# Expert 1's low weight parts are subtracted between the rests of tile 0's and tile 1's tokens

**Profiler page.** One profiled execution on the slowest core, in us unless ns is written; L12 is line 12 of the kernel. 1 busy time (PEld: TensorE's weight loads), 2 busy tenths in 40 slices (PEclk: granted clock), 3 DMA queues, 4 the chain that ended last, 5 costly groups with the idle time before them and its releaser, 6 DMA issues. The chain is left out here.

```text
span 1123.2 us, 16264 instructions
## 1 busy us (share of the span) xinstructions
PE 903.3 (80%) x5148; PEld 719.4 (64%) x5149; DVE 673.1 (60%) x1099; ACT 446.1 (40%) x827; POOL 589.4 (52%) x481
## 2 busy tenths in 40 slices
PE   5777767899969999779997789726189999998770
PEld 2344345577856667665776657726189999997770
DVE  5198789886888867976878433285034444442243
ACT  2555754457654476543555112231023333332220
POOL 2158785766666676657776132018653356535105
PEclk9889777999969999988999689858589999999795
DMA  9450021000170000530003000047413333112104
GB/s 320 165 189 1 2 112 38 8 8 1 49 254 1 15 1 2 200 101 8 8 1 125 27 7 8 20 159 238 102 36 115 119 114 114 37 37 78 48 26 148
DMA packets 48955, 85.45 MB, mean 76 GB/s; under 512 B 6292, under 2 KB 38696, under 8 KB 46856
## 3 DMA queue, kind: packets, MB, share of 16 engines
q1 hardware_dynamic: 43032, 65.77, 17.2%
q0 software_dynamic: 5872, 19.02, 5.5%
HBM read 65.64 MB, written 14.55 MB: 71 GB/s over the span
## 5 line engine op out<-in xcount | busy, mean ns | idle before, releaser
L413 POOL TENSOR_TENSOR u<-dtx,b_all 128x512 f32<-128x512 f32 x256 | 324.9, 1281 | 175.9 <-DVE h L662 171.6
L662 DVE TENSOR_TENSOR_SCAN h<-da,u 128x512 f32<-128x512 f32 x256 | 307.3, 1214 | 54.9 <-ACT da L497 33.1
L497 ACT ACTIVATE da<-dt_,a_neg 128x512 f32<-128x512 f32 x256 | 174.4, 690 | 105.1 <-DVE h L662 104.4
L785 PEld LDWEIGHTS ysum<-ident,h 128*128 128x128 f32 x1024 | 129.5, 152 | 93.4 <-DVE h L662 44.3
L785 PE MATMUL ysum<-ident,h 128*128 128x128 f32 x1024 | 157.6, 294 | 31.2 <-DVE h L662 24.7
L1412 DVE TENSOR_TENSOR hid<-act_,ps_u 128x352 f32<-128x352 f32 x78 | 40.5, 521 | 122.1 <-ACT act_ L1263 90.9
L965 PE MATMUL pv<-pT,ctx_n 128*128 128x128 f32 (+1 forms) x832 | 104.6, 276 | 1.4 <-DVE x_all L722 1.3
L965 PEld LDWEIGHTS pv<-pT,ctx_n 128*128 128x128 f32 (+1 forms) x832 | 98.4, 192 | 6.5 <-DVE x_all L722 3.2
L936 PE MATMUL pa<-ctx_t,xnT_a 128*128 128x401 f32 (+1 forms) x256 | 94.2, 502 | 3.8 <-DVE sim L645 1.9
L1263 ACT ACTIVATE act_<-ps_g 128x352 f32<-128x352 f32 x78 | 36.2, 465 | 139.3 <-PE ps_u L1523 93.8
L1547 PE MATMUL ps_y<-w_hi,hidT_hi 128*128 x234 | 67.0, 286 | 13.8 <-issue 11.3
(11 more groups left out here) (215 smaller groups left out, 1769.1 us busy)
## 6 DMA issues: line engine op xcount, KB each, us to landing
b_all<-b_dram SPq DMA_DIRECT2D x16, 1024.0 KB, 4.6
ctx_t<-in_ctxT SPq DMA_DIRECT2D x4, 1601.0 KB
ctx_n<-in_ctx SPq DMA_DIRECT2D x4, 1536.0 KB
ffn_sorted<-yg SPq DMA_DIRECT2D x1, 4992.0 KB, 22.6
ffn_sorted<-y_sb SPq DMA_DIRECT2D x39, 128.0 KB
tok_in<-tok SPq DMA_DIRECT2D x35, 128.0 KB
mask<-in_mask SPq DMA_DIRECT2D x16, 200.1 KB, 2.4
w_raw<-in_w1T SPq DMA_DIRECT2D x4, 704.0 KB
```

Of the source, the lines that this page charges most:

```text
L413: nc.gpsimd.tensor_tensor(u[:, i % 2, :], dtx[:, j % 2, :], b_all[:, n, :], ALU.mult).then_inc(u_ok, 1)
L497: nc.scalar.activation(da[i % DS][:], dt_[:, j % 2, :], ACT.Exp, scale=a_neg[:, j, n:n + 1]).then_inc(da_ok, 1)
L662: nc.vector.tensor_tensor_scan(h[:, i % HS, :], da[i % DS][:], u[:, i % 2, :], 0.0, ALU.mult, ALU.add).then_inc(scan_ok, 1)
L785: last = nc.tensor.matmul(ysum[:, t * P:(t + 1) * P], h[:, i % HS, t * P:(t + 1) * P], ident[:], is_transpose=True, start=n == 0 and t == ...
```

**Starting point.**

- median of 3 runs: 1125.84 us (1123.97 to 1127.27)
- profiled execution, its own time: 1125.0 us
- span of the profile: 1123.2 us
- PE busy: 903.3 us (80%)
- PE weight loads busy: 719.4 us (64%)
- DVE busy: 673.1 us (60%)
- ACT busy: 446.1 us (40%)
- POOL busy: 589.4 us (52%)

**Task.**

```python
def _L0_ffn_ref(x, Wg, W1, W2, W3):         # D = 256, H = 704, E = 8, 2048 tokens
    xt = x.reshape(B * S, D)
    scores = xt @ Wg.T
    topk_scores, topk_idx = jax.lax.top_k(scores, 2)
    gate = jax.nn.silu(jnp.einsum('td,ehd->teh', xt, W1))
    up = jnp.einsum('td,ehd->teh', xt, W2)
    y = jnp.einsum('teh,edh->ted', gate * up, W3)
    onehot = jax.nn.one_hot(topk_idx, E, dtype=x.dtype)
    w = jnp.einsum('tke,tk->te', onehot, topk_scores)
    out = jnp.einsum('te,ted->td', w, y)
```

**Change tried.** VectorE's call `split_rest(1)`, two subtractions over 128x2816 and 128x1536 elements, is moved from behind `multiply(0, 0)` to between the rests of the tokens of tile 0 and tile 1. Nothing else is changed.

```diff
                 split_rest(0)
                 rest_of_tokens(0, 0)
+                split_rest(1)
                 rest_of_tokens(1, 1)
                 multiply(0, 0)
-                split_rest(1)
 
                 def pair(i):
                     for k in range(2):
```

**Predicted.** The standstill until 813.47 us, set by GpSimd's 39 gathers, and gapless TensorE from 840 us were taken as bounds; minus 0.4 us at most directly, plus or minus 1.5 us in the gathers' end, gave 1125.3 us, range 1119.5 to 1131.

**Outcome.** The kernel needs nearly the same time, 0.25% more.

The changed kernel takes 1128.69 us (median of 18 runs, 1127.65 to 1130.9) against 1125.99 us for the kernel before (19 runs, 1123.97 to 1127.83). The ratio is 1.0025, with a 95% interval of 1.0018 to 1.0032: a small but clear loss of 2.7 us, in place of the gain of half a microsecond that was predicted. The time lies inside the predicted range of 1119.5 to 1131 us, and a change within 0.3% was the outcome given the best chance; the direction is the other one.

A forecast was written before the change was run, and what follows sets the result against it.

The forecast's parts named there:

- a change within 0.3%: Outcome for the whole kernel's time: chance 0.51, against 0.23 for faster and 0.26 for slower by over 0.3%.
- VectorE has room for the subtraction before its first product: VectorE, first tiles: the 4.75 us subtraction runs from 762.61 to near 767.4, without delaying the product at 768.04.
- tile 0's hidden rest then comes some 3 us earlier: VectorE, tile 0: the hidden values' rest, which waited for the subtraction until 775.5, can run near 772.7.
- The direct gain of 0.4 us: TensorE at 776.84: it idled only 0.43 us for tile 0's hidden rest; at most that is saved, probably not kept.
- the standstill ends with GpSimd's gathers: From about 786 us until 813.47: GpSimd's 39 gathers set the standstill's end, just behind the last one, issued at 810.73.
- their end hardly moves: End of GpSimd's 39 gathers: the move doesn't shorten them; plus or minus 1.5 us.
- a shift at 820 us arrives at the end: TensorE is busy without a gap from 840 us on, so whatever shift is there at 820 us reaches the end.
- that stretching only moves forward with the subtraction: GpSimd's gathers: one took 3.72 us instead of 0.96 while VectorE subtracted; this would only come earlier.
- plus or minus 1.5 us: Uncertainty given to the end of the gathers, beside the direct gain of at most 0.4 us.
- The way named to the other side: Expert 1's reload, issued 8 us earlier beside the first, makes tile 2's gather late; TensorE has done less when the standstill begins.
- The price given, 5 us: Extra TensorE work left after 813 us if the standstill is met with less done, giving 1131 us.

**Why the prediction was wrong.**

Some words first. TensorE tells the other engines by signals (semaphore increments) that a product is done. Tile by tile it does gate and up (two halves; ScalarE's silu follows each), the transposes of the hidden values, and the down product, whose result VectorE copies out. GpSimd fetches the tokens of all 39 tiles in one run of gathers. While that run lasts there is a standstill in both kernels, near 786 to 813 us in the kernel before: TensorE nearly stops and its signals reach the other engines late. A signal that is held up in it is called caught. The reload is the fetch of expert 3's weights over expert 1's raw ones.

The main cause: VectorE's subtraction over two SBUF operands had been stopping GpSimd's gathers from 771 to 775 us, just while TensorE worked on tile 1, and TensorE's signals of that time got through. The change moved that stop to 764 to 769 us. From then on the gathers ran unbroken, one every 1.26 us, and the signals of tile 1's second half and of tile 0's down product were caught: ScalarE's silu ran at 796.52 us instead of 776.44, VectorE's copy of tile 0 at 818.31 instead of 779.65. TensorE, which needed the product behind that silu, stood idle for 13.46 us and had less done when the standstill ended. In both kernels it ran densely again 60.0 us after the start of expert 0's subtraction, but the changed kernel then came to tile 2's hidden values 5.7 us later. A higher clock in what followed gave back 1.9 us, and the other 3.8 us stayed until the end (in the two profiled executions, whose own times lie 4.7 us apart; the medians lie 2.7 us apart).

Two runs bear this out. With a stop put back alone, under VectorE's new order (GpSimd idle for 7.58 us before its seventh gather), both ran at once, at 781.96 and 784.12 us. With the subtraction all but left out of the kernel before, so that there was no such stop, both silus of tile 1 were caught and the kernel took 1134.32 us instead of 1126.77. What no run did is to bring the old time back: with the stop put back the kernel took 1136.35 us, since the last gather came 7.8 us later; TensorE met the end of the standstill with as much done as in the kernel before. That the caught signals are what cost the 2.7 us is therefore read from the traces, and not shown by a run that returns them.

Point by point:

- That VectorE has room for the subtraction before its first product, and that tile 0's hidden rest then comes some 3 us earlier, was right: the subtraction ran from 763.18 to 767.9, the product at 768.72 followed ScalarE and not the subtraction, and the rest came at 772.73, 3.4 us earlier counted from expert 0's subtraction.
- The direct gain of 0.4 us didn't come: the down product that was to profit began 4.3 us later by the same count, behind late tokens of tile 2 and a stretch at half clock. That delay isn't the loss: with the reload issued at its old time, tile 2's tokens were there, the product began as early as in the kernel before, and the kernel still took 1129.43 us.
- That the standstill ends with GpSimd's gathers, and that their end hardly moves, was right in its first half: the last gather came 0.5 us later, and with 23 of the 39 gathers issued later the standstill moved with them, to about 820 to 846 us. But its end isn't one time for all: ScalarE was freed 1.8 us after the last gather's instruction had ended in the kernel before, VectorE 5.5 us after it in the kernel after, and with the stop put back alone ScalarE was freed 0.75 us before the last gather began.
- That a shift at 820 us arrives at the end was right: 3.8 us at tile 2's result, and at least that at the end.
- The step that failed is "that stretching only moves forward with the subtraction". It counted a stretched gather only as time added to the end of the gathers, the same wherever it lies, at plus or minus 1.5 us; that it is also a break in their run was put at nothing. Where the break lies decided which of TensorE's signals got through, and so how much TensorE had done at the end of the standstill. With the break put back alone the silu and the copy each started 0.3 us behind the start of TensorE's last matmul; with it taken away tile 1's silus came 51.0 and 56.7 us after the start of expert 0's subtraction instead of 17.0 and 18.9, and the kernel was 7.5 us slower with less work.
- The way named to the other side, a standstill met with less work done, is what happened, but for another reason than the one given, the reload beside the first one. The reload did have a part in making tile 2's tokens late by 1.93 us; holding it back, or keeping the fourth gather short, or both, left the kernel at 1129.2 to 1130.0 us. The price given, 5 us, was too high: 2.7 us. That the time lies inside the range is luck as far as the mechanism goes: the sum behind it has no term for what happened.

The Trainium skill states in "SBUF — State Buffer", section "SBUF: two separate sides", that a VectorE operation that takes the port pair shared with GpSimd keeps GpSimd from writing the descriptors of its DMAs. This case's traces agree: gathers of 0.96 us took 3.72, 4.70 and 4.84 us under the subtraction.

What stays open is why a run of gathers holds up TensorE, and exactly when. Signals whose matmul was recorded up to 2 us after the run had reached full rate came through at once. Those recorded 11 us or more into it, with the gathers going on, were late by 14.9 us and more. In between there were both: in the kernel before one at 4.6 us was 4 us late and one at 6.7 us was 32 us late, while in the kernel after one at 9.4 us came through at once. So the age of the run isn't all that decides. Meanwhile the DMA engines were only 0.36 busy. Whether the signals queue, or TensorE itself executes late behind its records, the traces can't tell. The Trainium skill's "Runtime: NRT & Kernel Launch", section "Instruction fetch mechanics", says that each engine's code is refilled by DMA. Late code would be a candidate, but no run here shows that it was what waited: from 790 to 812 us neither kernel's trace has a transfer of the instruction queues.

**What to carry to other kernels.**

Before moving an operation into idle time, list what it blocks, not only what blocks it: an operation that stops another engine may be of use by stopping it, and then its place matters even when its length doesn't. In this kernel a long run of indirect gathers lay badly beside the start of a pipeline, where each engine waits for the next; issue what the next tiles need and try the rest where the engines are far from waiting on each other. The gain here was small: with the old order, issuing 23 of the 39 gathers later took 2.6 us off, and with the new order nothing (1129.72 us). And when a stretch shows an engine idle "remote" for tens of microseconds, compare which instructions lie before and behind it in both kernels: its length may be fixed, its content isn't.

**What the runs showed of the hardware that was not expected.**

- While GpSimd issued indirect gathers at full rate (one of 128 rows of 1 KB every 1.26 us), TensorE's signals reached other engines up to 37 us late, with the DMA engines 0.34 to 0.38 busy at about 100 GB/s. With part of the gathers issued later this struck inside the loop as well: TensorE's matmuls began to be spaced out 8.2 and 8.6 us after the gathers had begun again, and one signal was caught after 5.4 us.
- In the same stretch TensorE's own matmuls start at distances near multiples of 0.70 us (2.10, 1.40 and 2.11 in these lines of the kernel before; in its later down products the distance is 0.12 us):

```profile
793.16 0.37 PE L1547 MATMUL ps_y<-w_lo,hidT_hi 128*128 x1 [1.73 <-issue]
795.26 0.37 PE L1547 MATMUL ps_y<-w_hi,hidT_lo 128*128 x1 [1.73 <-issue]
796.66 0.37 PE L1547 MATMUL ps_y<-w_hi,hidT_hi 128*128 x1 [1.03 <-issue]
798.77 0.37 PE L1547 MATMUL ps_y<-w_lo,hidT_hi 128*128 x1 [1.74 <-issue]
```

- ScalarE and VectorE were not slowed between themselves there: VectorE's product came 0.5 us after ScalarE's silu began, as elsewhere (796.52 and 797.01). What was seen to be late came from TensorE.
